# Four recurrent layers with experts between them: where the split of an expert's values, the turn of its rows and the last early receptance stand

## The chip, the cores and the metric

The kernel runs on one core of a Trainium2 chip. The metric is device time in microseconds (us). Three runs of the kernel before gave 802.52, 804.24 and 806.35: a median of 804.24. The engines have these names in the profile: PE is TensorE's matmuls and PEld its weight loads, DVE is VectorE, ACT is ScalarE, POOL is GpSimd, SP is the engine that issues most DMAs.

## What is computed

The input x is 128 sequences of 64 steps of 256 values. Four layers are added to it one after the other, each `x = x + layer(x)`: a gated recurrence (L0), a mixture of experts (L1), a recurrence with one gate (L2) and a plain tanh recurrence (L3). The change lies in L1:

```
xk = x + (xprev - x) * time_maa_k
xr = x + (xprev - x) * time_maa_r
e  = token_id * 5099 % 16                       # the expert of a token
slot = e * 512 + (its place among that expert's tokens), dropped past 512
h  = square(relu(expert_in[e] @ w_key[e]))      # 512x256 @ 256x512
y  = (h @ w_value[e]) gathered back by slot     # 512x512 @ 512x256
out = sigmoid(xr @ w_recept.T) * y
```

All of it is 32-bit floating point.

## The kernel before, in words

The program is written engine by engine: each engine has its own list of instructions, executed in order, and engines wait for each other on semaphores (`wait_ge`). So the order of the calls in each engine's list is the order of its work.

**Three phases.** First come the 64 steps of L0 (`pair_a`). Meanwhile each step's rows xk are turned and scattered by GpSimd to their slots in a DRAM tensor `rows`. Then come the 16 experts, then L2 and L3 together, two steps at a time (`pair_c`), with the gathers of the experts' rows.

**Split products.** A product whose operands are not multiplied in one pass is split: each operand is a high half (ScalarE copies it to the type fp32r) and a low half (VectorE subtracts the high half from the original), and TensorE does three passes: high x high, high x low, low x high. So each split operand costs one ScalarE and one VectorE instruction. In the code they are `high_...` and `low_...`, and all low halves have line 1122.

**An expert**, e, with buffer set u = e % 2:

- its rows (`ein`, 512 rows of 256) are loaded by SP (`load_rows`, lines 344 and 348), turned into two PSUM banks TT, and split into `einr` (`split_in` line 915, `low_in`). Expert 0's rows are turned by TensorE (`turn_first`, line 574); those of the others by VectorE (`turn_in`, line 1347).
- `hidden` (line 585): 24 matmuls in four groups f of six, into two PSUM banks in turn. Group f may start when the Relu of group f - 2 has emptied its bank. For each group ScalarE takes the Relu (line 929), VectorE the square (line 1362), ScalarE the high half (`high_sq`, line 920) and VectorE the low half (`low_sq`).
- `project` (line 597): 48 matmuls, twelve for each f, that wait for that group's low half (`hid_lo`).
- ScalarE copies the result to `yo` (line 950), SP stores it (line 354).

For the experts ahead, the weights come by DMA (`load_kv`, lines 339 and 340) and are split: `high_value`/`low_value` (lines 780 and 1122) for expert e + 1 and `high_key`/`low_key` (lines 773 and 1122) for expert e + 2. Before the change, ScalarE's list in expert e begins with `high_value(e + 1)`, and VectorE's begins with `turn_in(e + 1)` and `low_value(e + 1)` (in expert 0 the turn stands behind the last low half instead). The inputs of the next expert and its key split stand at the end of both lists.

SP's list, for each expert: wait for the splits that free the weight buffer, load the weights of e, wait for the turn of expert e - 1 (it frees `ein`), load the rows of e, wait for and store the output of e - 2. Each waits behind the one before.

**Receptances.** The products of xr with `w_recept` are made for pairs of steps n. The first ten (EARLY = 10) are made around the end of L0 and just ahead of the experts (`early_rec`, line 461; the sigmoid is `early_sig`, line 793), in PSUM banks 6, 4 and 2 in turn, which are also the experts' banks. So TensorE waits for all ten sigmoids (`rec_sig`) before the experts. For pair 10 the difference, the mix, the high and the low half (`deltas` line 1192, `mix_r` line 1187, `high_xr`, `low_xr`) are made during expert 0, and the difference and the mix of pair 11 ahead of expert 1. Their products run right behind the last expert.

Of the kernel before, what the change touches and what calls it, by code (L numbers as in the profile page):

```python
# [58 lines left out]
EARLY = 10  # L59
# [18 lines left out]
def build(nc, x, cond, ids, cmats, mats, smats, vecs, w_key, w_value, out, turned, rows, yrows):  # L78
    with ExitStack() as ctx:
# [348 lines left out]
        def _(pe):  # L428
# [160 lines left out]
            def project(e, u, last=False):  # L589

                pe.wait_ge(value_lo, e + 1)
                wait_past(pe, o_ready, (e - 1) * 2)
                for f in range(FT):
                    pe.wait_ge(hid_lo, e * FT + f + 1)
# [14 lines left out]

            for n in range(5, EARLY):  # L610
                early_rec(n)
            turn_first()
            pe.wait_ge(rec_sig, EARLY)
            experts(0)
# [115 lines left out]
        def _(act):  # L730
# [170 lines left out]
            for n in range(7, EARLY):  # L901
                early_sig(n - 4)
                early_high(n)
            for n in range(EARLY - 4, EARLY):
                early_sig(n)
# [16 lines left out]
            def expert(e, u, sent, ahead, last=False):  # L922
                if not last:

                    high_value(e + 1, 1 - u, sent + u)
                for f in range(FT):
                    act.wait_ge(h_mm, e * FT + f + 1)
                    wait_past(act, sq_ready, e * FT + f - 1)
                    act.activation(hrel[:, f % 2, :], HB[f % 2][:, :], ACT.Relu).then_inc(rel_ready, 1)  # L929
                    if f > 0:  # L930
                        high_sq(e, f - 1)
                high_sq(e, FT - 1)
                if not last:
                    split_in(e + 1)
                if isinstance(e, int) and e == 0:
                    high_xr(EARLY, 0, 0, 1)
                if ahead is not None:
# [9 lines left out]
                for j in range(2):  # L947
                    if last and j == 1:
                        act.wait_ge(o_mm, E)
                    act.activation(yo[:, u, 2 * j:2 * j + 2, :].rearrange("p s d -> p (s d)"),  # L950
                                   OB[2 * u + j][:, :], ACT.Copy).then_inc(o_ready, 1)

            split_in(0)
            high_key(1, 1, 0)
            expert(0, 0, 0, 1)
# [101 lines left out]
        def _(dve):  # L1057
# [292 lines left out]
            def expert(e, u, n, key=True, last=False):  # L1350

                first = isinstance(e, int) and e == 0
                if not (last or first):
                    turn_in(e + 1, 1 - u, n + u)
                if not last:
                    low_value(e + 1, 1 - u)
                for f in range(FT):
                    dve.wait_ge(rel_ready, e * FT + f + 1)
                    if f == 0:
                        wait_past(dve, o_mm, e)  # L1360
                    wait_past(dve, hid_lo, e * FT + f - 1)
                    dve.tensor_tensor(hsq[:, f % 2, :], hrel[:, f % 2, :], hrel[:, f % 2, :], ALU.mult)\  # L1362
                       .then_inc(sq_ready, 1)
                    if f > 0:
                        low_sq(e, f - 1)
                low_sq(e, FT - 1)
                if first:
                    turn_in(1, 1, 0)
                if not last:
                    low_in(e + 1)  # L1370
                if key and not last:
                    low_key(e + 2, u)

            low_in(0)
            deltas(EARLY, 0)
            mix_r(EARLY, 0, 1)
            low_key(1, 1)
            expert(0, 0, 0)
            low_xr(EARLY, 0, 0)
            deltas(EARLY + 1, 0)  # L1380
            mix_r(EARLY + 1, 0, 1)
            expert(1, 1, 0)
            with dve.Fori(1, E // 2 - 1) as i:
                expert(2 * i, 0, i)
                expert(2 * i + 1, 1, i)
            expert(E - 2, 0, E // 2 - 1, key=False)
            expert(E - 1, 1, E // 2 - 1, last=True)

# [97 lines left out]
            n = EARLY + 3  # L1486
# [174 lines left out]
```

## Time and profile before

| | |
|---|---|
| median of the three runs | 804.24 us |
| the profiled execution: time | 805.41 us |
| its span, first to last instruction | 803.70 us |
| mean granted TensorE clock | 0.997 |
| busy: PE / PEld | 771.5 / 742.9 us (96% / 92%) |
| busy: DVE / ACT / POOL | 628.9 / 466.4 / 280.0 us (78% / 58% / 35%) |
| L0 and the early receptances | 0 to about 349 us |
| the 16 experts | about 349 to 537 us |
| L2 and L3 | about 537 to 804 us |

Busy time counts an engine's own instructions. A stretch in which an engine waits for another shows as an idle gap ahead of an instruction, with the one that ended it. The span is that of one execution, and its time is a little longer; neither need be the median. Times in the rows further down count from the start of the span.

### The profile page before, as it was taken

What the parts mean: (1) busy time and instruction counts of PE and PEld (TensorE: products, weight loads), DVE (VectorE), ACT (ScalarE), POOL (GpSimd) and SP (SyncE); (2) the same over time, 40 slices, a digit from 0 to 9 for tenths busy, and PEclk for the clock granted to TensorE, in tenths of its full rate; (3) what the DMA queues carried; (4) which work ended last, traced back from release to release, by engine and by line L of the source; (5) the groups of instructions that cost most, each with busy time, mean ns of one, the idle gap of its engine ahead of it and who ended that gap; (6) DMA issues with size and microseconds to landing.
All of it is one profiled execution on the core that took longest, in us unless ns stands there. A gap on an engine that the chain in (4) does not pass through costs nothing.

```text
span 803.7 us, 18845 instructions
## 1 busy us (share of the span) xinstructions
PE 771.5 (96%) x6182; PEld 742.9 (92%) x6182; DVE 628.9 (78%) x1439; ACT 466.4 (58%) x1070; POOL 280.0 (35%) x296
## 2 busy tenths in 40 slices
PE   8999999999999988988999999997999999999996
PEld 8989999999999878977888898896999999999996
DVE  5877667676667888978888888867988889777772
ACT  5344444444444434656777777754667676666674
POOL 3337555555555545600000000006343434344411
PEclk9999999999999999999999999999999999999998
DMA  9956555663333222246786778513354544455543
GB/s 335 309 142 167 143 138 133 159 212 78 85 82 82 73 69 61 77 131 173 169 209 181 166 176 209 131 53 92 70 111 86 105 91 91 107 119 117 117 79 66
DMA packets 119052, 104.38 MB, mean 130 GB/s; under 512 B 72674, under 2 KB 97769, under 8 KB 118882
## 3 DMA queue, kind: packets, MB, share of 16 engines
q1 hardware_dynamic: 107826, 78.19, 36.2%
q0 software_dynamic: 10608, 24.77, 14.9%
q10 hardware_dynamic: 576, 0.92, 0.3%
q8 instruction: 19, 0.31, 0.2%
q14 instruction: 23, 0.19, 0.1%
HBM read 54.30 MB, written 49.68 MB: 129 GB/s over the span
## 4 chain that ended last, share of the span: by engine, by line
PE 50%; DVE 4%; ACT 1%; issue 1%; DMA 1%; ACTq 0%; DVEq 0%; POOLq 0%
PE bank L461 14%; PE bank L440 14%; PE bank L597 11%; PE bank L585 9%; PE bank L628 2%; DVE wvr L1122 0%; DVE hsq L1362 0%; DMA yrow<-yrows,slot_i 0%; DVE hidr L1122 0%; ACT hidr L920 0%; DVE wkr L1122 0%; DMA yrows<-yo 0%; DVE bank L1347 0%; DVE dx L1192 0%; DVE xsp L1122 0%
## 5 line engine op out<-in xcount | busy, mean ns | idle before, releaser
L440 PE MATMUL bank<-h,wm 128*128 128x128 f32 x2032 | 248.6, 275 | 0.8 <-ACT h L1000 0.8
L440 PEld LDWEIGHTS bank<-h,wm 128*128 128x128 f32 x2032 | 237.5, 192 | 1.4 <-ACT h L1000 1.0
L461 PE MATMUL bank<-xsp,wr_g 128*128 128x256 f32 x1152 | 165.9, 288 | 0.0
L1587 POOL DMA_INDIRECT yrow<-yrows,slot_i x64 | 71.8, 1122 | 224.3 <-DMA yrows<-yo 201.1
L461 PEld LDWEIGHTS bank<-xsp,wr_g 128*128 128x128 f32 x1152 | 143.9, 189 | 0.0
L597 PEld LDWEIGHTS bank<-wvr,hidr 128*128 128x128 f32 x768 | 93.0, 191 | 7.2 <-issue 7.1
L597 PE MATMUL bank<-wvr,hidr 128*128 128x256 f32 x768 | 95.4, 284 | 3.4 <-DVE hidr L1122 3.4
L1538 POOL TENSOR_TENSOR xs<-xs,h 128x256 f32<-128x256 f32 x63 | 46.4, 736 | 144.2 <-DVE h L1289 133.9
L585 PE MATMUL bank<-einr,wkr 128*128 128x512 f32 x384 | 93.4, 396 | 1.7 <-DVE einr L1122 1.2
L585 PEld LDWEIGHTS bank<-einr,wkr 128*128 128x128 f32 x384 | 70.0, 188 | 20.3 <-ACT hrel L929 5.1
L848 ACT ACTIVATE rg<-bank 128x256 f32<-128x256 f32 x63 | 24.2, 384 | 109.7 <-PE bank L440 109.7
L440 PE MATMUL bank<-rg,wm 128*128 128x128 f32 x504 | 67.8, 277 | 9.5 <-DVE rg L1272 9.3
L1596 POOL DMA_DIRECT2D out<-h x31 | 30.2, 974 | 129.4 <-ACT h L1000 117.2
L440 PEld LDWEIGHTS bank<-rg,wm 128*128 128x128 f32 x504 | 61.4, 191 | 12.2 <-DVE rg L1272 12.1
L1550 POOL DMA_INDIRECT rows<-ein,slot_i x64 | 67.5, 1055 | 12.3 <-issue 10.6
L1428 DVE TENSOR_TENSOR gz<-g,xs 128x128 f32<-128x128 f32 x128 | 34.1, 290 | 37.6 <-ACT g L988 37.0
L1272 DVE TENSOR_TENSOR rg<-rg,h 128x128 f32<-128x128 f32 x126 | 37.5, 337 | 32.3 <-ACT rg L848 32.1
L1541 POOL TENSOR_TENSOR dx<-xs 128x256 f32<-128x256 f32 x63 | 60.1, 954 | 4.9
L920 ACT ACTIVATE hidr<-hsq 128x512 fp32r<-128x512 f32 x64 | 40.2, 628 | 25.0 <-DVE hsq L1362 24.8
L461 PE MATMUL bank<-x2s,wr 128*128 128x256 f32 x372 | 51.6, 287 | 1.1 <-DVE x2s L1122 1.1
L832 ACT ACTIVATE bank<-v 128x512 f32<-128x512 f32 x90 | 51.5, 598 | 0.9
L461 PE MATMUL bank<-x3s,wr 128*128 128x256 f32 x372 | 51.5, 287 | 0.1
(137 smaller groups left out, 1248.4 us busy)
## 6 DMA issues: line engine op xcount, KB each, us to landing
rows<-zeros SPq DMA_DIRECT2D x4, 2048.0 KB
wkv<-w_key SPq DMA_DIRECT2D x16, 512.0 KB, 4.6
wkv<-w_value SPq DMA_DIRECT2D x16, 512.0 KB, 6.0
out<-xs SPq DMA_DIRECT2D x31, 256.0 KB, 3.1
out<-h POOLq DMA_DIRECT2D x31, 256.0 KB, 4.3
turned<-quad SPq DMA_DIRECT2D x244, 32.0 KB
ein<-turned SPq DMA_DIRECT2D x61, 128.0 KB, 2.0
ein<-rows SPq DMA_DIRECT2D x60, 128.0 KB, 5.7
```

What stands on the lines that cost most here:

```text
L440: mm = pe.matmul(dst(o), w[:, k, o * P:(o + 1) * P], rhs(k), start=start and o == 0 and k == 0, stop=k == K - 1, skip_group_check=True)
L461: mm = pe.matmul(pair_of(bk)[:, o, :, :], wr_of(m)[:, m % 3, a, k, o * P:(o + 1) * P], rhs(b, k), start=not seeds and (o, k, a, b) == (0, ...
L585: mm = pe.matmul(HB[f % 2][:, :], wkr[:, u, a, k, f * P:(f + 1) * P], einr[:, b, k, :], start=k == 0 and (a, b) == (HI, HI), stop=k == K - ...
L597: mm = pe.matmul(OB[2 * u + s // 2][:, (s % 2) * D:(s % 2 + 1) * D], hidr[:, a, f, s * P:(s + 1) * P], wvr[:, u, b, f, :], start=f == 0 an ...
L832: act.activation(gates[g][q][:, :], v2[:, g, :, :, :].rearrange("p k s b -> p (k s b)"), ACT.Copy)\
L920: act.activation(hidr[:, HI, f, :], hsq[:, f % 2, :], ACT.Copy).then_inc(hid_hi, 1)
L1272: dve.tensor_tensor(rg[:, k, :], rg[:, k, :], hp[:, half(k)], ALU.mult).then_inc(rh_ready, 1)
L1428: dve.tensor_tensor(gz[:, half(k)], g2[:, half(k)], xs[:, bass.ds(t * W + W + k * B, B)], ALU.mult)\
L1538: pool.tensor_tensor(xs[:, at(t)], xs[:, at(t)], h[:, 1 - u, :], ALU.add).then_inc(x1_ready, 1)
L1541: pool.tensor_tensor(dx[:, u, :], xs[:, at(t - 1)], xs[:, at(t)], ALU.subtract).then_inc(dx_ready, 1)
L1550: pool.indirect_dma_start(rows, bass.IndirectOffsetOnAxis(slot_i[:, t:t + 1], axis=0), row[:, u, :], None, bounds_check=last_slot, oob_is_ ...
L1587: pool.indirect_dma_start(yrow[:, u, :], None, yrows, bass.IndirectOffsetOnAxis(slot_i[:, t:t + 1], axis=0), bounds_check=zero_row, oob_is ...
```

## The change

On ScalarE and VectorE the split of the next expert's values moves from the beginning of each expert to its end: `high_value` behind the last `high_sq` and ahead of `split_in`, `low_value` behind `low_in` and ahead of `low_key`. VectorE's `turn_in` moves from the beginning of the expert to between the third and the last `low_sq`, in expert 0 too.

At the start of the experts TensorE turns expert 0's rows ahead of the tenth receptance and no longer waits for the tenth sigmoid there; that wait moves to the value product of expert 1. ScalarE does `split_in(0)` ahead of the tenth sigmoid, behind a wait for the tenth low half. The difference, mix, high and low half of pair 10 and the difference and mix of pair 11 move from expert 0 and 1 to just ahead of the last expert (VectorE) and inside it, behind its first Relu and first square.

```diff
@@ TensorE
                 pe.wait_ge(value_lo, e + 1)
                 wait_past(pe, o_ready, (e - 1) * 2)
+                if isinstance(e, int) and e == 1:
+                    pe.wait_ge(rec_sig, EARLY)
...
-            for n in range(5, EARLY):
+            for n in range(5, EARLY - 1):
                 early_rec(n)
             turn_first()
-            pe.wait_ge(rec_sig, EARLY)
+            early_rec(EARLY - 1)
+            pe.wait_ge(rec_sig, EARLY - 1)
             experts(0)
@@ ScalarE
-            for n in range(EARLY - 4, EARLY):
+            for n in range(EARLY - 4, EARLY - 1):
                 early_sig(n)
...
             def expert(e, u, sent, ahead, last=False):
-                if not last:
-
-                    high_value(e + 1, 1 - u, sent + u)
                 for f in range(FT):
...
                     act.activation(hrel[:, f % 2, :], HB[f % 2][:, :], ACT.Relu).then_inc(rel_ready, 1)
+                    if last and f == 0:
+                        high_xr(EARLY, 1, 0, 1)
                     if f > 0:
                         high_sq(e, f - 1)
                 high_sq(e, FT - 1)
                 if not last:
+                    high_value(e + 1, 1 - u, sent + u)
                     split_in(e + 1)
-                if isinstance(e, int) and e == 0:
-                    high_xr(EARLY, 0, 0, 1)
...
+            act.wait_ge(xr_lo, EARLY)
             split_in(0)
+            early_sig(EARLY - 1)
             high_key(1, 1, 0)
@@ VectorE
             def expert(e, u, n, key=True, last=False):
-                first = isinstance(e, int) and e == 0
-                if not (last or first):
-                    turn_in(e + 1, 1 - u, n + u)
-                if not last:
-                    low_value(e + 1, 1 - u)
                 for f in range(FT):
...
+                    if last and f == 0:
+                        low_xr(EARLY, 1, 0)
                     if f > 0:
                         low_sq(e, f - 1)
+                if not last:
+                    turn_in(e + 1, 1 - u, n + u)
                 low_sq(e, FT - 1)
-                if first:
-                    turn_in(1, 1, 0)
                 if not last:
                     low_in(e + 1)
+                    low_value(e + 1, 1 - u)
                 if key and not last:
                     low_key(e + 2, u)
 
             low_in(0)
-            deltas(EARLY, 0)
-            mix_r(EARLY, 0, 1)
             low_key(1, 1)
             expert(0, 0, 0)
-            low_xr(EARLY, 0, 0)
-            deltas(EARLY + 1, 0)
-            mix_r(EARLY + 1, 0, 1)
             expert(1, 1, 0)
...
             expert(E - 2, 0, E // 2 - 1, key=False)
+            for n, p in ((EARLY, 1), (EARLY + 1, 0)):
+                deltas(n, p)
+                mix_r(n, p, 2)
             expert(E - 1, 1, E // 2 - 1, last=True)
```

## Rows read from the trace of the kernel before

**Rows 1.** Busy time by stretch: experts 4 to 14; expert 15.

```profile
core 0: us, PE busy (x) PEld busy (x) DVE busy (x) ACT busy (x) POOL busy (x), PEclk, DMA share, GB/s
399.73:526.13 126.40, 126.40 (x795) 111.06 (x794) 109.84 (x154) 91.92 (x153) 0.00 (x0) 1.00 0.68 170
...
526.13:537.35 11.22, 11.22 (x75) 10.26 (x74) 7.86 (x13) 6.59 (x12) 0.00 (x0) 1.00 0.14 48
```

**Rows 2.** Timeline of weight loads, experts 0 to 2 (brackets: idle before, what ended it).

```profile
349.49 5.29 PEld L585 LDWEIGHTS bank<-einr,wkr 128*128 128x128 f32 x24 [1.46 <-issue]
355.87 5.81 PEld L597 LDWEIGHTS bank<-wvr,hidr 128*128 128x128 f32 x48 [1.09 <-issue]
361.61 2.60 PEld L585 LDWEIGHTS bank<-einr,wkr 128*128 128x128 f32 x12
...
370.48 5.80 PEld L597 LDWEIGHTS bank<-wvr,hidr 128*128 128x128 f32 x48 [2.74 <-issue]
376.21 2.60 PEld L585 LDWEIGHTS bank<-einr,wkr 128*128 128x128 f32 x12
```

**Rows 3.** Timeline of a middle expert that begins at 422.71.

```profile
422.87 1.32 DVE L1347 STREAM_TRANSPOSE bank<-ein 128x512 f32<-128x512 f32 x2
...
424.00 1.06 ACT L780 ACTIVATE wvr<-wkv 128x1024 fp32r<-128x1024 f32 x1
...
424.95 0.60 ACT L929 ACTIVATE hrel<-bank 128x512 f32<-128x512 f32 x1
425.10 1.23 DVE L1122 TENSOR_TENSOR wvr<-wkv,wvr 128x1024 fp32r<-128x1024 f32 x1 [0.91 <-ACT wvr L780]
...
425.60 2.63 PEld L585 LDWEIGHTS bank<-einr,wkr 128*128 128x128 f32 x12 [0.29 <-ACT hrel L929]
...
426.24 1.29 DVE L1362 TENSOR_TENSOR hsq<-hrel 128x512 f32<-128x512 f32 x2
426.50 1.93 SPq L348 DMA_DIRECT2D ein<-rows  x4
...
427.62 0.69 DVE L1122 TENSOR_TENSOR hidr<-hsq,hidr 128x512 fp32r<-128x512 f32 x1
...
428.43 5.81 PEld L597 LDWEIGHTS bank<-wvr,hidr 128*128 128x128 f32 x48 [0.20 <-issue]
```

**Rows 4.** Timeline of expert 15, which begins at 526.13.

```profile
527.83 0.60 ACT L929 ACTIVATE hrel<-bank 128x512 f32<-128x512 f32 x1 [0.30 <-PE bank L585]
528.46 0.69 DVE L1362 TENSOR_TENSOR hsq<-hrel 128x512 f32<-128x512 f32 x1 [3.40 <-ACT hrel L929]
...
531.49 5.93 PEld L597 LDWEIGHTS bank<-wvr,hidr 128*128 128x128 f32 x48
...
533.23 1.47 DVE L1122 TENSOR_TENSOR hidr<-hsq,hidr 128x512 fp32r<-128x512 f32 x2
...
534.62 0.69 DVE L1192 TENSOR_TENSOR dx_even<-xs 128x512 f32<-128x512 f32 x1
...
535.82 0.88 DVE L1187 SCALAR_TENSOR_TENSOR xr_even<-dx_even,vec,xs 128x256 f32<-128x256 f32 x2
```

**Rows 5.** Timeline of the start of the experts.

```profile
345.70 1.48 PEld L461 LDWEIGHTS bank<-xrs,wr 128*128 128x128 f32 x12
...
347.13 0.90 PEld L574 LDWEIGHTS bank<-ident,ein 128*128 128x128 f32 x8
...
347.50 0.60 ACT L793 ACTIVATE rr_more<-bank 128x512 f32<-128x512 f32 x1 [0.82 <-PE bank L461]
347.99 1.08 ACT L915 ACTIVATE einr<-bank 128x512 fp32r<-128x512 f32 x2
...
348.69 1.29 DVE L1122 TENSOR_TENSOR einr<-bank,einr 128x512 fp32r<-128x512 f32 x2 [3.84 <-ACT einr L915]
```

**Rows 6.** Line 348, the loads of rows of experts 1 to 15 (durations in ns).

```profile
L348 SPq DMA_DIRECT2D ein<-rows x60: 321/342/823, 348.3 to 508.6; - x60
...
  DVE bank L1347: 1.5, 1
...
DMA to landing us min/median/max: 2.4/5.7/7.7
```

**Rows 7.** Line 344, the load of expert 0's rows (durations in ns).

```profile
L344 SPq DMA_DIRECT2D ein<-rows x1: 401/401/401, 341.8 to 341.8; - x1
...
DMA to landing us min/median/max: 4.1/4.1/4.1
```

## The prediction, made before the changed kernel ran

> **What bounds the kernel now.** I read the page's shares first: TensorE is busy in 96% of the span, and the chain that ended last is mostly TensorE. That average hides where the experts differ, so the second view is the table of stretches. From expert 4's first weight load to expert 15's, 11 experts take 126.40 us, 11.49 each. Expert 15 alone takes 11.22, with the same 72 matmuls at the same granted clock of 1.00, the upper of TensorE's two levels (2.4 GHz) [rows 1]. The reader is to see that 11.22 is what TensorE needs when nothing holds it; whatever is above it is wait.
>
> The third view is TensorE's weight loads in order of time, with what stood before them. Experts 0 and 1 are far from 11.22: expert 0 takes 361.61 - 349.49 = 12.12, expert 1 takes 376.21 - 361.61 = 14.60, with idle stretches of 1.09 and 2.74 before their value products [rows 2]. Experts 2 and 3 together take 399.73 - 376.21 = 23.52 [rows 1, 2].
>
> The fourth view is one middle expert, beginning at 422.71. There ScalarE splits the next expert's values (1.06 at 424.00) ahead of the first Relu, which starts at 424.95; TensorE's third group of hidden matmuls must wait for that Relu and loses 0.29 at its weight loads. VectorE does its half of the value split (1.23 at 425.10) ahead of the squares, so the first low half ends at 428.31 and the value product's loads wait 0.20 [rows 3]. Expert 15 has no next expert to prepare: its Relu comes at 527.83 - 526.13 = 1.70 us into the expert instead of 2.24, and there is no gap [rows 1, 4]. So the excess is an ordering matter, on two engines that are not full.
>
> **The change part by part.** I write times as us into an expert, from its first weight load.
>
> *Middle experts, values at the end.* After the change each expert's front has expert 15's order of instructions: Relu at 1.70, first square at 2.33, value product from 5.36; the third low half starts at 7.10 and the next VectorE operation could start 0.61 later, at 7.71 [rows 4]. What is moved must now fit behind it. VectorE: two transposes of the rows, 1.32 together with the next start 0.1 before their end (two squares of 0.69 take 1.29, so operations overlap by 0.09), so 7.71 to 9.03; last low half 8.93 to 9.62; the two low halves of the next input, 1.29 together [rows 3, 5], 9.55 to 10.85; the value low half, 1.23 with the next start after 1.14, 10.8 to 12.0; the key low half, the same size, 12.0 to 13.2. That is 2.0 into the next expert, whose first square is due at 2.33. So VectorE just fits. ScalarE is through with its last square copy before 7.88, where expert 15's last low half starts behind it (533.23 + 1.47 - 0.69): value high half (1.06) to 8.9, two input copies (1.08 [rows 5]) to 10.0, the key high half (of the value's size) to 11.0, free when the next output copy is due. TensorE wants the next input by 11.22 and has both halves by 10.85 plus a semaphore's 0.12 (the gap between 428.31 and 428.43 [rows 3]). It wants the last low half for its 37th load of the value product: 5.36 + 36 x 0.122 (5.93 over 48 loads [rows 4]) = 9.76; it gets it at 9.62 + 0.12 = 9.74. That is no margin at all. I cost it at nothing. Ends: nothing below, since no TensorE work goes; above, 0.24 an expert, taken up as the second case below.
>
> The period then is 11.22. Experts 2 to 13 run in a loop and expert 15 does not; no row separates the loop's turn, so I leave 0.03 for it by choice and take 11.25 (at 0 the sum is 0.4 better, at 0.1 it is 1.0 worse).
>
> *Rows turned later.* SP issues the next loads of rows behind the transposes, so at 9.0 instead of 3.8 (426.50 less 422.71; they go out last of the store, the weights and the rows). What stands behind them in SP's queue is the store of this expert's output, which cannot go before the value product ends at 11.2, and then the next weights: both keep their times. The wait of the weights now includes a value split that ends at 0.8 of the expert in which they go out, before that expert's store, so it delays nothing. Four issues take 1.93 in all [rows 3], the last beginning about 10.6; the rows are wanted at 7.71 + 11.25 = 18.96. That leaves 8.3 for a landing of 5.7 (median) to 7.7 (longest) [rows 6]: hidden.
>
> *Start: first rows turned ahead of the tenth receptance.* The rows of expert 0 are issued at 341.8 and take 4.1 [rows 7]: 345.9. Receptance 8 frees TensorE's loads at 345.70, where receptance 9 (1.48) starts now, so the turn starts at 346.05 instead of 347.13, takes 0.90, and receptance 9 follows from 346.95 to 348.45. The split on ScalarE stands behind the last sigmoid now (347.50, split 347.99); after the change it does not, and comes 0.7 after the turn's start, the low halves 0.7 after that (348.69 against 347.99): 346.75 and 347.45, both in time for TensorE. Expert 0 begins at 348.45, not 349.49 [rows 2, 5]: 1.04 gained. Ends: 0 if the rows are later than their recorded landing, 1.3 if they never hold TensorE.
>
> *Experts 0 and 1.* The receptance work of pair 10 and 11 (a subtraction, two mixes, a high and a low half each) leaves VectorE's queue there. The tenth sigmoid (0.32 behind its last load, as 347.50 stands to 347.18 [rows 5]) and the key split, of the value split's size, stand before expert 0's first Relu: 348.77 + 0.60 + 1.06 gives 350.4, Relu to 351.0, and the third hidden group, the 13th load of 24 in 5.29 [rows 2], wants it at 348.45 + 2.65 = 351.10, so no stall by 0.1. VectorE's key half ends at 351.6, first square 352.25, first low half 353.7; the product is due at 348.45 + 5.36 = 353.81: no stall. So expert 0 costs 11.22 and expert 1 a normal 11.25. The new wait of expert 1's value product on the tenth sigmoid (done at 349.35) is met ten microseconds early.
>
> *Last expert.* The moved receptance work lands ahead of it: behind VectorE's half of expert 15's values, which ends at 0.8 into expert 15 (there is no key to split there), come a subtraction and two mixes, twice. The recorded subtraction takes 0.69 and the two mixes 0.88 [rows 4], so 3.0 to 3.1 in all with the overlaps, until 3.9. The first square slips from 2.33 to 3.8, and one more low half (0.69) stands behind it before the second square. Square to 4.5, receptance low half to 5.1, second square to 5.7, first low half 5.63 to 6.32; TensorE goes on at 6.44 instead of 5.36. The later halves catch up (second at 7.5, wanted at 7.9). Price 1.08. Ends: 0 if it hides, 3.1 if all of it reaches TensorE. The receptances after the experts need these halves at 12.3, long after.
>
> **The sum.** Start -1.04. Experts 0 to 14 take 176.64 now (349.49 to 526.13) and 11.22 + 14 x 11.25 = 168.72 then: -7.92 (experts 0 and 1: 4.25, 2 and 3: 1.02, 4 to 14: 2.65). Last expert +1.08. Together -7.88; behind the experts nothing changes but the start. The profiled execution took 805.41 (span 803.70), 1.17 above the median of 804.24. So 797.5 for such an execution, 796.4 against the median.
>
> **Rivals.**
>
> *VectorE's operations stand end to end* and the last low half is late. The pair rows above speak against it [rows 3]. If behind the third low half (end 7.79, 0.69 behind its start) each had to wait for the end of the last, two transposes of 0.70 and a low half would end at 9.88, TensorE would go on at 10.00 instead of 9.76: 0.24 in each of 15 experts, 3.6. Time: 796.4 + 3.6 = 800.0. Chance 0.14, mostly because the margin is nothing even without it.
> The Trainium skill (VectorE: DVE Perf Modes, The DRAIN you can't avoid) says the next operation does not start until the pipe is empty, some op-duration less 266 ns later. By that rule, as an estimate, squares would start 1.1 us apart and 14 operations would not fit in 11.5 us, so this change would have nowhere to put the values; the trace, with starts 0.6 apart, does not agree.
>
> *Experts 0 and 1 keep their stalls*, because the key and value halves delay the first products from their new place as they did from the old: the change does not do there what it says. Then 4.25 goes: 800.6. Against it is the schedule above; for it, its margins of 0.1. Chance 0.08.
>
> *Slower: the rows come late.* VectorE waits in order for the rows, now with a last low half behind them; today the same wait delays only preparation. One such wait shows: 1.5 us at expert 3, with the longest landing of 7.7 [rows 6]. It decides once landing passes 8.3, and the whole is slower past 8.9 (0.6 x 14 eats the gain). At 9.3 each of 14 experts loses 1.0: 796.4 + 14 = 810. Against it: the weights, which today are issued just ahead of the rows, are then six microseconds ahead. Chance 0.06.
>
> **How the numbers follow.** The forecast has 0.72. Its own range is 794 to 798.5: no price at the last expert (1.08 better) and 1.3 instead of 1.04 at the start give 795.1, less one for the spread of medians (runs go from 802.5 to 806.4); a last expert at 3.1 gives 798.4. The range that takes in the second and third case too is 794.0 to 800.8. About 0.5% (4 us) can be told from no change: faster is below 800.2. Nearly all of the forecast, over half of the second case and a third of the third lie there: 0.82. Same 0.12, slower 0.06.
>
> **What would show it.** In the profile after: the first Relu 1.7 into each expert; no idle before the hidden and value loads of the middle experts; periods of 11.2 to 11.3; expert 0 beginning near 348.5; one stall of about 1 us before expert 15's value product. An idle stretch before the 37th value load points to the second case, a wait of the transposes for rows to the last, and both would make the forecast wrong.

## The result, and the profile after

The changed kernel took 797.70 us (median of five runs, 794.74 to 798.54); the kernel before, run beside it, 806.10 (802.52 to 807.10). The ratio is 0.9891, 95% interval 0.9866 to 0.9916: faster by 1.1%. The forecast was 796.4 with a range of 794.0 to 800.8. It was taken from the first three runs of the kernel before (804.24), so the gain forecast is 7.8; by the medians run side by side the gain is 8.4.

The profiled execution took 794.74 with a span of 793.0. In it every expert from 0 to 13 takes 11.22 us (expert 0: 11.21). Below are the stretches that answer to [rows 1]: experts 4 to 14, then expert 15. 123.61 / 11 is 11.24, against 11.49 before; expert 15 now takes 12.16.

```profile
core 0: us, PE busy (x) PEld busy (x) DVE busy (x) ACT busy (x) POOL busy (x), PEclk, DMA share, GB/s
391.18:514.79 123.61, 123.61 (x794) 112.92 (x793) 107.94 (x155) 93.00 (x153) 0.00 (x0) 1.00 0.61 177
514.79:526.95 12.16, 11.47 (x75) 10.19 (x74) 11.78 (x21) 7.34 (x13) 0.00 (x0) 1.00 0.13 44
```

The weight loads in order of time answer to [rows 2]: the turn, the tenth receptance, experts 0 and 1, and then experts 14 and 15. The idle stretches of 1.09 and 2.74 in experts 0 and 1 are gone; one of 1.09 stands in expert 15. Expert 14 alone has a small one, without a bracket: its first 36 value loads end at 513.23 and the 37th starts at 513.38. It takes 11.41.

```profile
344.05 0.85 PEld L574 LDWEIGHTS bank<-ident,ein 128*128 128x128 f32 x8 [0.22 <-DMA ein<-rows]
344.87 1.48 PEld L461 LDWEIGHTS bank<-xrs,wr 128*128 128x128 f32 x12
346.31 5.31 PEld L585 LDWEIGHTS bank<-einr,wkr 128*128 128x128 f32 x24
351.66 5.94 PEld L599 LDWEIGHTS bank<-wvr,hidr 128*128 128x128 f32 x48
357.52 5.32 PEld L585 LDWEIGHTS bank<-einr,wkr 128*128 128x128 f32 x24
362.88 5.93 PEld L599 LDWEIGHTS bank<-wvr,hidr 128*128 128x128 f32 x48
368.74 5.32 PEld L585 LDWEIGHTS bank<-einr,wkr 128*128 128x128 f32 x24
...
503.38 5.32 PEld L585 LDWEIGHTS bank<-einr,wkr 128*128 128x128 f32 x24
508.74 4.49 PEld L599 LDWEIGHTS bank<-wvr,hidr 128*128 128x128 f32 x36
513.38 1.48 PEld L599 LDWEIGHTS bank<-wvr,hidr 128*128 128x128 f32 x12
514.79 5.32 PEld L585 LDWEIGHTS bank<-einr,wkr 128*128 128x128 f32 x24
521.21 5.82 PEld L599 LDWEIGHTS bank<-wvr,hidr 128*128 128x128 f32 x48 [1.09 <-issue]
```

The next fence is the timeline of a middle expert that begins at 402.40, and answers to [rows 3]. ScalarE has no split ahead of the first Relu now (1.79 into the expert; the copy of the previous expert's output, from 402.80, is done by then), and the third hidden group does not wait. The transposes stand at 7.70, the last low half at 8.92, the value low half at 10.71, and the key low half at 11.83.

```profile
402.40 5.32 PEld L585 LDWEIGHTS bank<-einr,wkr 128*128 128x128 f32 x24
...
404.19 0.60 ACT L929 ACTIVATE hrel<-bank 128x512 f32<-128x512 f32 x1 [0.29 <-PE bank L585]
...
407.76 5.93 PEld L599 LDWEIGHTS bank<-wvr,hidr 128*128 128x128 f32 x48
...
410.10 1.31 DVE L1350 STREAM_TRANSPOSE bank<-ein 128x512 f32<-128x512 f32 x2
410.16 1.04 ACT L783 ACTIVATE wvr<-wkv 128x1024 fp32r<-128x1024 f32 x1
...
411.32 0.67 DVE L1125 TENSOR_TENSOR hidr<-hsq,hidr 128x512 fp32r<-128x512 f32 x1
411.62 2.02 SPq L348 DMA_DIRECT2D ein<-rows  x4
...
413.11 1.20 DVE L1125 TENSOR_TENSOR wvr<-wkv,wvr 128x1024 fp32r<-128x1024 f32 x1
...
414.23 1.21 DVE L1125 TENSOR_TENSOR wkr<-wkv,wkr 128x1024 fp32r<-128x1024 f32 x1
```

VectorE in expert 15, which answers to [rows 4]: the moved receptance work pushes the first square to 518.60, 3.81 into the expert, and the first low half ends at 521.09.

```profile
518.60 0.69 DVE L1360 TENSOR_TENSOR hsq<-hrel 128x512 f32<-128x512 f32 x1
519.20 0.69 DVE L1125 TENSOR_TENSOR xrs<-xr_even,xrs 128x512 fp32r<-128x512 f32 x1
...
519.80 0.69 DVE L1360 TENSOR_TENSOR hsq<-hrel 128x512 f32<-128x512 f32 x1
...
520.40 0.69 DVE L1125 TENSOR_TENSOR hidr<-hsq,hidr 128x512 fp32r<-128x512 f32 x1
```

The loads of rows (line 348, durations in ns) answer to [rows 6]. They land in 2.8 us now (median; 5.7 before), and no engine waits for them.

```profile
L348 SPq DMA_DIRECT2D ein<-rows x60: 321/341/787, 345.2 to 503.0; - x60
...
DMA to landing us min/median/max: 2.3/2.8/4.2
```

Where the 10.67 us between the two profiled executions (805.41 and 794.74) went, in the terms of the sum:

| term | predicted | measured |
|---|---|---|
| start, from the issue of expert 0's rows to its first load | -1.04 | 6.43 - 7.66 = -1.23 |
| experts 0 and 1 | -4.25 | 22.43 - 26.72 = -4.29 |
| experts 2 and 3 | -1.02 | 22.44 - 23.52 = -1.08 |
| experts 4 to 14 | -2.65 | 123.61 - 126.40 = -2.79 |
| expert 15 | +1.08 | 12.16 - 11.22 = +0.94 |
| sum | -7.88 | -8.45 |
| L0, ahead of the change | 0 | 339.88 - 341.83 = -1.95 |
| behind the experts, to the end of the time (1.7 of it outside the span) | 0 | 267.79 - 268.06 = -0.27 |

The -1.95 is no effect of the change but belongs to these two executions: the first 24 matmuls of L0, which the change does not touch, took 5.19 us in the one execution and 3.15 in the other. In the 14 profiled executions of this document, whose L0 is the same, expert 0's rows are issued at 339.45 to 342.54.

### The profile page after: what moved, and what is told of

Its sections match the earlier page's. It is cut to its first block, busy times and chain, and to the rows that moved or that the text cites. A ratio compares the mean times of both kernels' runs of the same rounds, so it can differ in the third digit from the quotient of the medians.

```text
span 793.0 us, 18846 instructions
## 1 busy us (share of the span) xinstructions
PE 765.3 (97%) x6182; PEld 743.1 (94%) x6182; DVE 625.0 (79%) x1439; ACT 467.9 (59%) x1070; POOL 281.3 (35%) x296
## 4 chain that ended last, share of the span: by engine, by line
PE 51%; DVE 4%; issue 1%; DMA 1%; ACT 1%; DVEq 0%; ACTq 0%; POOLq 0%
PE bank L461 14%; PE bank L440 14%; PE bank L599 11%; PE bank L585 10%; PE bank L631 2%; DMA yrow<-yrows,slot_i 0%; DVE hidr L1125 0%; DVE hsq L1360 0%; DVE wvr L1125 0%; DMA yrows<-yo 0%; DVE xsp L1125 0%; DVE xrs L1125 0%; DVE wsrc L1213 0%; ACT h L1003 0%; DVE xs L1421 0%
## 5 line engine op out<-in xcount | busy, mean ns | idle before, releaser
L585 PE MATMUL bank<-einr,wkr 128*128 128x512 f32 x384 | 90.1, 390 | 0.0
L1549 POOL DMA_INDIRECT rows<-ein,slot_i x64 | 67.7, 1057 | 12.2 <-issue 10.8
L1360 DVE TENSOR_TENSOR hsq<-hrel 128x512 f32<-128x512 f32 x64 | 44.2, 692 | 20.1 <-ACT hrel L929 16.9
L991 ACT ACTIVATE g<-bank,vec 128x128 f32<-128x128 f32 x128 | 40.1, 364 | 19.7 <-PE bank L440 19.2
```

The lines of the kernel that those rows point to most:

```text
L585: mm = pe.matmul(HB[f % 2][:, :], wkr[:, u, a, k, f * P:(f + 1) * P], einr[:, b, k, :], start=k == 0 and (a, b) == (HI, HI), stop=k == K - ...
L991: act.activation(g2[:, half(k)], pair_of(banks[q])[:, k, s, :], ACT.Sigmoid, bias=vec[:, V_B2, k:k + 1]).then_inc(g_sig, 1)
L1549: pool.indirect_dma_start(rows, bass.IndirectOffsetOnAxis(slot_i[:, t:t + 1], axis=0), row[:, u, :], None, bounds_check=last_slot, oob_is_ ...
```

## The experiments

Each is the changed kernel with one edit; times are medians, and each ratio is to the kernel before, run beside it on the same chip. "Stage" is the time from the first weight load of expert 0 to the first receptance behind expert 15 in the profiled execution: 187.86 before, 180.64 after. "Behind it" is the rest, to the last instruction: 266.35 before. Runs of one kernel differ by up to 6 us, so the stage shows small differences that the medians do not. Helpers and lines shift by a few numbers between kernels.

| kernel | time | ratio [95%] | stage | behind it |
|---|---|---|---|---|
| after | 797.70 | 0.9891 [0.9866, 0.9916] | 180.64 | 266.1 |
| value_back | 804.81 | 0.9988 [0.9972, 1.0005] | 187.49 | 267.3 |
| high_front | 801.53 | 0.9939 [0.9914, 0.9964] | 184.05 | 267.7 |
| xr_back | 796.94 | 0.9901 [0.9875, 0.9927] | 180.46 | 266.1 |
| start_back | 797.37 | 0.9897 [0.9870, 0.9924] | 180.63 | 266.3 |
| turn_front | 797.19 | 0.9893 [0.9864, 0.9923] | 181.16 | 267.3 |
| turn_last | 796.38 | 0.9901 [0.9870, 0.9931] | 181.03 | 266.2 |
| spread_last | 799.41 | 0.9922 [0.9891, 0.9953] | 179.74 | 270.8 |
| best | 799.39 | 0.9915 [0.9888, 0.9942] | 179.56 | 269.4 |
| best_rec13 | 798.50 | 0.9925 [0.9897, 0.9953] | 179.57 | 268.9 |
| best_warm | 796.16 | 0.9899 [0.9868, 0.9930] | 179.62 | 268.6 |
| after_rec13 | 796.95 | 0.9895 [0.9864, 0.9926] | 180.67 | 267.6 |
| after_warm | 794.99 | 0.9875 [0.9859, 0.9892] | 180.65 | 266.1 |

**value_back**: the value split back at the beginning of the expert, on both engines.

```diff
 ScalarE, VectorE: def expert(...)
+    if not last: high_value(e + 1, ...)     # VectorE: low_value(e + 1, 1 - u)
     for f in range(FT):
...
-        high_value(e + 1, 1 - u, sent + u)  # VectorE: low_value(e + 1, 1 - u)
```

> The changed kernel, with the split of the next expert's values put back to the beginning of each expert on ScalarE and VectorE; the turn of the rows and all else stay changed. Theory (the order of the value split holds up the first Relu and the first square): experts 2 to 13 go from 11.22 back to 11.4 to 11.5 us each, with an idle gap of about 0.3 before the third hidden group and one before the value product; experts 0 and 1 get stalls again, 1 to 2 us; in all 4 to 6 us slower than the changed kernel. Rival (the gain of the middle experts comes from the rows being turned and loaded later): they stay at 11.2 and the total stays within 1 us.

The weight loads of expert 1 in value_back show three waits. The first two are those of [rows 3]. The third, ahead of the 37th value load, is not in the kernel before: the last low half, behind the transposes that still stand ahead of it, now starts 9.53 into the expert (369.82) instead of 8.92.

```profile
360.29 2.60 PEld L585 LDWEIGHTS bank<-einr,wkr 128*128 128x128 f32 x12
363.18 2.61 PEld L585 LDWEIGHTS bank<-einr,wkr 128*128 128x128 f32 x12 [0.29 <-ACT hrel L931]
366.01 4.38 PEld L599 LDWEIGHTS bank<-wvr,hidr 128*128 128x128 f32 x36 [0.21 <-issue]
370.54 1.49 PEld L599 LDWEIGHTS bank<-wvr,hidr 128*128 128x128 f32 x12 [0.16 <-DVE hidr L1126]
371.96 2.60 PEld L585 LDWEIGHTS bank<-einr,wkr 128*128 128x128 f32 x12
```

The periods are 11.67 and 11.76 in turn, above what was expected, and the stage loses 6.85 (4 to 6 expected): 7.79 in experts 0 to 14, while expert 15 is back at 11.22. With the values in front, the rest of the change is worth 0.37 of stage and the start's 1.2. That 0.37 is the net of two things: experts 0 and 1 take 24.02 instead of 26.72 before, and experts 2 to 14 take 152.25 instead of 149.92, with the third wait.

**high_front**: only ScalarE's half back in front.

```diff
 ScalarE: def expert(...)
+    if not last: high_value(e + 1, 1 - u, sent + u)
     for f in range(FT):
...
-        high_value(e + 1, 1 - u, sent + u)
```

> The changed kernel, with the high half of the next values back at the beginning of the expert on ScalarE, and the low half on VectorE left at the end. Theory (two separate stalls, one for each engine): the Relu stall is back, 0.2 to 0.3 ahead of the third hidden group, the stall ahead of the value product is not: 11.4 to 11.5 for each expert, 3 to 4 us slower than the changed kernel in all. First rival (ScalarE's place matters little): 11.22. Second rival (the two moves only work together): 11.7 as with both put back.

Only the wait for the Relu comes back (0.28 to 0.37 in experts 1 to 14, 0.74 in expert 0), the value product waits for nothing; the stage loses 3.41. So the two halves make two separate waits. Their prices do not simply add. Experts 4 to 14 take 11.43 each here, 11.49 in the kernel before, with both halves and the turn in front, and 11.71 in value_back, whose third wait the kernel before does not have. So of the 0.27 that a middle expert lost before, ScalarE's place alone makes 0.21. VectorE's half alone in front was not tried: it subtracts the high half and so cannot come ahead of it.

```profile
405.60 2.60 PEld L585 LDWEIGHTS bank<-einr,wkr 128*128 128x128 f32 x12
408.57 2.60 PEld L585 LDWEIGHTS bank<-einr,wkr 128*128 128x128 f32 x12 [0.37 <-ACT hrel L931]
411.21 5.93 PEld L599 LDWEIGHTS bank<-wvr,hidr 128*128 128x128 f32 x48
```

**xr_back**: the receptance work of pairs 10 and 11 back in experts 0 and 1.

```diff
 VectorE
+deltas(EARLY, 0); mix_r(EARLY, 0, 1)                # ahead of low_key(1, 1)
+low_xr(EARLY, 0, 0); deltas(EARLY + 1, 0); mix_r(EARLY + 1, 0, 1)   # behind expert(0)
-for n, p in ((EARLY, 1), (EARLY + 1, 0)): deltas(n, p); mix_r(n, p, 2)
 ScalarE: high_xr(EARLY, ...) from expert 15 back to the end of expert 0
```

> The changed kernel, with the receptance work of pairs 10 and 11 put back to experts 0 and 1. Theory: expert 0 has VectorE idle for 1.4 us ahead of its key half, so the two mixes there cost at most 0.3; the low half, difference and mixes ahead of expert 1's first square (2.1 us) stall its value product by 1.5 to 2; expert 15 goes from 12.16 to 11.22: in all 0.5 to 1.5 us slower than the changed kernel. Rival (all 4.25 us of experts 0 and 1 were this work): 3 to 3.5 us slower.

Expert 15 is free of its stall (11.22), and expert 1 has one instead and takes 12.17: 0.89 before the product, 0.17 at the 37th load.

```profile
358.25 5.32 PEld L585 LDWEIGHTS bank<-einr,wkr 128*128 128x128 f32 x24
364.46 4.37 PEld L599 LDWEIGHTS bank<-wvr,hidr 128*128 128x128 f32 x36 [0.89 <-issue]
369.01 1.49 PEld L599 LDWEIGHTS bank<-wvr,hidr 128*128 128x128 f32 x12 [0.17 <-DVE hidr L1125]
```

The work costs 0.95 in expert 1 and 0.94 in expert 15; with the values at the end, moving it was worth nothing (180.46 against 180.64).

**start_back**: the turn and `split_in(0)` behind the tenth receptance again, with its sigmoid waited for.

```diff
 TensorE
-early_rec(EARLY - 1)                     # behind turn_first()
-pe.wait_ge(rec_sig, EARLY - 1)
+pe.wait_ge(rec_sig, EARLY)               # early_rec(EARLY - 1) ahead of turn_first()
 ScalarE
-act.wait_ge(xr_lo, EARLY)
 split_in(0)
-early_sig(EARLY - 1)                     # ahead of split_in(0) again
```

> The changed kernel, with expert 0's rows turned behind the tenth receptance again and all ten sigmoids waited for ahead of the experts. Theory: expert 0 begins 1.2 us later counted from the load of its rows (7.6 to 7.7 us behind that load instead of 6.4), and everything behind it moves by the same. Rival (the input of expert 0 comes early enough to absorb it in expert 0's own waits): under 0.4 us.

From the issue of the rows to expert 0 it is 7.67 again (6.43 after): 1.24 for this part, and the wait of 1.46 returns. The stage does not contain it, and the median (797.37) does not show it.

```profile
346.31 0.90 PEld L574 LDWEIGHTS bank<-ident,ein 128*128 128x128 f32 x8
348.67 2.37 PEld L585 LDWEIGHTS bank<-einr,wkr 128*128 128x128 f32 x11 [1.46 <-issue]
```

**turn_front and turn_last**: VectorE's `turn_in` at the beginning of the expert as before (in expert 0 it keeps its new place), or behind the last low half.

```diff
 VectorE: def expert(...)
+    if not (last or first): turn_in(e + 1, 1 - u, n + u)   # turn_front
     for f in range(FT):
...
-    if not last: turn_in(e + 1, 1 - u, n + u)              # both
+    if first: turn_in(1, 1, 0)                             # turn_front
     low_sq(e, FT - 1)
+    if not last: turn_in(e + 1, 1 - u, n + u)              # turn_last
```

> The changed kernel, with the turn of the rows back at the beginning of each expert but the first, the values at the end. Theory: the turn ends about 3.1 into the expert instead of the key half at 2.0, the first square slips from 2.33 to 3.1, its low half to about 5.1, just ahead of the value product's 5.36: 11.22 stays, or up to 0.1 more. Rival (the turn in front holds up the value product as the value split did): 0.3 to 0.6 more for each expert, 4 to 8 us in all.

> The changed kernel, with the turn of the rows behind the last low half instead of between the third and the last. Theory (VectorE only just fits, and what matters is that nothing stands ahead of the squares): last low half at 7.9 to 8.6 into the expert, transposes to 9.8, input halves to 11.2, value 12.3, key 13.5, against a first square due at 11.22 + 2.33 = 13.55: experts 0 to 13 stay at 11.22, and the gap of 0.16 ahead of expert 14's 37th value load goes. Rival (the turn must stand early so that ScalarE's input copy comes in time): 0.3 to 0.7 us more for each expert, 4 us or more in all.

In both the middle experts stay at 11.22. In turn_front expert 1's value product waits 1.22, because VectorE stands 1.17 at the transposes for the rows, and expert 15's waits 0.75; the rows there land in 5.7 again (median). In turn_last expert 14's gap is gone, but expert 15 starts its VectorE work later and waits 1.61 and 0.19. So once the values stand at the end, the turn's place changes the stage by about 0.5 us (181.16 and 181.03 against 180.64).

**spread_last**: pair 11's subtraction, its mixes and pair 10's low half placed between expert 15's later squares, where VectorE has gaps. **best** adds turn_last.

```diff
 VectorE
-for n, p in ((EARLY, 1), (EARLY + 1, 0)): deltas(n, p); mix_r(n, p, 2)
+deltas(EARLY, 1); mix_r(EARLY, 1, 2)
 in expert(15):
-    low_xr(EARLY, 1, 0)                 # behind the first square
+    deltas(EARLY + 1, 0)                # behind the first square
...
+    mix_r(EARLY + 1, 0, 2)              # ahead of the last low half
     low_sq(e, FT - 1)
+    low_xr(EARLY, 1, 0)
```

> The changed kernel, with the receptance work ahead of expert 15 spread inside it: only pair 10's difference and mixes stay ahead of it; pair 11's difference goes behind the first square, its mixes ahead of the last low half, pair 10's low half behind it. Theory (the stall of 1.09 before expert 15's value product is VectorE's queue ahead of the first and second square): the stall goes, expert 15 takes 11.2 to 11.3 instead of 12.16, 0.9 us faster. Rival (the stall comes from ScalarE's copy of pair 10 behind the first Relu, which stays): the stall stays above 0.7.

> The changed kernel with two edits: the receptance work spread inside expert 15, and the turn behind the last low half. Theory: experts take 16 x 11.22 = 179.5 us from expert 0's first load to the last, 1.1 less than the changed kernel's 180.6. What comes behind is open: with the same spread the stretch behind the experts had TensorE at its lower clock for some microseconds (granted 0.61 and 0.66) and took 4.7 us more. If that was chance (the gathers came late in that execution), the median falls to 1 us below the changed kernel's; if it follows from the shorter last expert, the total is 1 to 3 us above it.

Expert 15's stall goes, as the theory had it (0.16 of it is left in best), but not the 0.9 us that it promised: by medians both kernels are 1.7 us slower than the changed one, with intervals that overlap, and in the profiled executions 3 to 5 us are lost behind the stage. The second store of the last outputs takes SP 0.97 to 1.02 us to issue instead of 0.38, the first gather takes GpSimd 2.40 to 2.42 instead of 1.30, and TensorE sits idle for 3.77 before the first turn of gathered rows (2.12 after). Then its granted clock falls. First POOL and PEld of best in the timeline there, then its clock before, during and after the fall (PEclk; 0.50 is 1.2 GHz, TensorE's lower level; columns as in the first table of the result). The profile of spread_last has the same fall, to 0.67 over 5.2 us, behind 3.79 of idle time.

```profile
533.11 2.42 POOL L1589 DMA_INDIRECT yrow<-yrows,slot_i  x1 [192.11 <-DMA yrows<-yo]
...
537.45 0.20 PEld L631 LDWEIGHTS bank<-ident,yrow 128*128 128x128 f32 x2 [3.77 <-issue]
537.62 2.44 PEld L461 LDWEIGHTS bank<-xrs_odd,wr 128*128 128x128 f32 x12
```

```profile
533.88:537.40 3.52, 0.01 (x1) 0.00 (x0) 1.52 (x4) 1.23 (x2) 2.91 (x3) 1.00 0.12 37
537.40:541.50 4.10, 4.02 (x22) 4.05 (x23) 2.10 (x5) 0.60 (x1) 3.00 (x3) 0.58 0.34 96
541.50:545.00 3.50, 3.50 (x34) 3.50 (x33) 1.88 (x6) 1.20 (x4) 1.26 (x2) 1.00 0.25 75
```

**best_rec13 and best_warm** ask whether the idle stretch is the cause: one fills it with a receptance moved up, the other with matmuls that nobody reads.

```diff
 TensorE, first_pair() of best
+receptance(EARLY + 3, 1, REC[1], 2)     # best_rec13
+pe.wait_ge(rec_sig, EARLY + 2)          # best_warm
+keep_warm(20, ident)                    # best_warm
 pe.wait_ge(o_ready, E * 2)
 turn_y(0, 0, 0, 1)
-receptance(EARLY + 3, 1, REC[1], 2)     # best_rec13
```

> The kernel 'best' with one change: TensorE makes receptance 13 ahead of the first turn of gathered rows instead of behind it. In 'best' TensorE was idle for 3.77 us there and its granted clock then fell to 0.50 for about 3 us. Theory A (the idle stretch is what drops the clock): the receptance fills 1.5 us of the idle stretch at full rate, the granted clock stays at 0.95 to 1.00 in the 8 us behind the first turn, and from the last expert's end to the end of the span 268.5 to 269.5 us pass instead of 270.0 to 270.8; time about 797.8. Theory B (the late gathers are the cost, and the fall of the clock has another cause): the gathers are issued as late as in 'best' and the clock falls all the same; time 799 to 799.5. Both expect the issue of the first gather to stay at about 2.4 us, since nothing on that engine changes.

> The kernel 'best' with 20 extra matmuls of 128 columns that nobody reads, ahead of the first turn of gathered rows, where TensorE was idle for 3.77 us; the order of all else is kept. Theory A (idle drops the clock): they take about 2.6 us at full rate and end before the rows land, the granted clock stays at 0.95 to 1.00 behind the first turn, receptance 13 takes 1.5 to 1.7 us instead of 2.7, and 1.5 us are gained: about 797.9. Theory B (another cause): clock and time as in 'best', 799 to 799.5. In both the late first gather (2.4 us of issue) stays.

In best_warm the clock stays at 1.00 (the lines below: the filled stretch, and the 4 us behind it). Its four runs have a mean clock of 0.997 to 0.999 and take 795.95 to 798.16, where four of best's six have 0.991 to 0.995 and take 799.07 to 801.06; best's other two, with 0.997 and 0.999, take 796.34 and 796.44, as best_warm does at its median. Each extra matmul is recorded as two, so they took 4.63 us instead of 2.6, until the first turn and a little past its rows' landing; the first gather took 1.05 to issue there, which was not expected. That gather goes out ahead of the place where best's clock falls, so its time is no effect of the clock, and not all that best_warm gains need be the clock's.

```profile
531.16:535.62 4.46, 4.46 (x42) 4.46 (x41) 1.71 (x4) 1.23 (x2) 3.51 (x4) 1.00 0.31 88
535.62:539.70 4.08, 4.08 (x38) 4.08 (x37) 2.30 (x5) 0.83 (x2) 2.04 (x2) 1.00 0.22 64
```

In best_rec13 the clock holds behind the first turn too, but falls 13 us later, behind an idle stretch of 2.45 that the kernels have there. First the weight load (2.64 where 1.48 is usual), then the clock ahead of it and behind:

```profile
549.34 2.64 PEld L461 LDWEIGHTS bank<-xrs_odd,wr 128*128 128x128 f32 x12 [2.45 <-DVE xrs_odd L1125]
```

```profile
547.00:549.30 2.30, 0.13 (x2) 0.00 (x0) 2.27 (x5) 1.26 (x2) 1.74 (x2) 0.99 0.15 34
549.30:552.00 2.70, 2.66 (x12) 2.66 (x13) 2.08 (x4) 0.00 (x0) 2.09 (x3) 0.50 0.50 171
```

So theory A held at the place that was filled: the clock fell in both profiles with the long idle stretch and in neither where it was filled. These are four executions, and two of best's six runs show no loss although nothing was filled. The second fall takes 1.2 on that receptance alone, part of why 798.50 lies nearer to best than to the 797.8 expected.

**after_rec13**: the same receptance moved up in the changed kernel, by the same lines.

> The changed kernel with one change: receptance 13 ahead of the first turn of gathered rows. There TensorE was idle for 2.12 us and the clock did not fall. The receptance fills 1.5 us of this, but the first turn then comes 0.4 us later, and what follows waits for the second gather and for the first two steps. Theory: within 0.5 us of the changed kernel (796 to 798), since the second gather's landing decides the next turn. Rival: TensorE's list behind it gets shorter by the whole 1.5 us and the time falls to about 796.

796.95, as the theory had it: a wait of 1.01 for the second gather takes the place of the one removed, and this profile too has a fall of the clock, to 0.50, at 549.3 to 552.

**after_warm**: the changed kernel with both idle stretches behind the experts filled.

```diff
 TensorE, first_pair()
+pe.wait_ge(rec_sig, EARLY + 2)
+keep_warm(7, ident)
 pe.wait_ge(o_ready, E * 2)
 turn_y(0, 0, 0, 1)
...
+pe.wait_ge(rec_sig, RA - 1)
+keep_warm(8, ident)
 receptance(RA, 1, REC[1], 2)
```

> The changed kernel with extra matmuls of 128 columns that nobody reads, put into the two idle stretches of TensorE behind the last expert: 7 ahead of the first turn of gathered rows (about 1.6 us into a stretch of 1.9), and 8 ahead of receptance 15 (about 1.9 us into one of 2.4). Theory A (idle stretches are what lets the clock fall behind the experts in some executions of the changed kernel): no fall of the granted clock between the last expert and 560 us, runs with a mean clock of 0.995 become rare, and the median falls from 797.7 to 795.5 to 796.5, since the fastest runs (794.7) had no fall to lose. Theory B (the 4 us between the runs come from the start of the program alone): the median stays at 797 to 798 and clocks of 0.995 stay as common as in the changed kernel, 3 runs of 5.

All four runs have a mean granted clock of 0.998 or 0.999 and lie between 794.35 and 795.68. In the changed kernel three of five have 0.995 and take 797.70 to 798.54; the two with 0.998 take 794.74 and 796.70. The stage is the same (180.65), and the clock is 1.00 from 530 to 560. By its median it is the fastest version here: 1.25% below the kernel before, and 2.7 us below the changed kernel, though the two intervals overlap and the two were not run side by side. This is what theory A expected, but four runs against five do not prove it, and the time ahead of the experts moves by as much from one execution to the next (3.1 us, above).

## Why the prediction was right, and what in it was not

**What bounded the kernel: right.** The excess of an expert over 11.22 was the order of work on ScalarE and VectorE. With the values at the end it is gone but for 0.19 in expert 14 and the price paid in expert 15, and the schedule written down from [rows 3 to 5] holds to about 0.2 us: transposes at 7.70 (7.71 predicted), last low half at 8.92 (8.93), value low half at 10.71 (10.8), key low half at 11.83 (12.0). value_back and high_front show that this place, and not something that moved along with it, makes the gain of the middle experts: with both halves in front it is gone, and ScalarE's half alone costs 3.4 of stage. That VectorE's half held up the product is shown as a wait of its own (0.20 before), but in the kernel before it added only 0.06 an expert (11.49 against 11.43, with the turn in front as well).

**Loop allowance: not needed.** The 0.03 by choice for the loop's turn measured 0.00, worth 0.4 in the sum. The margin of nothing at the 37th value load held in 14 of 15 experts, so costing it at nothing was right by a hair and not by a reason; expert 14 lost 0.19. That idle stretch is the sign that the prediction gave for its second case, but the mechanism of that case is not there: the four operations of 0.69 in expert 15 above start 0.60 apart, before the end of the one ahead. The Trainium skill (VectorE: DVE Perf Modes, The DRAIN you can't avoid) has the next operation wait for an empty pipe, but its section also says, which the prediction left out, that one that is not held starts earlier; the starts 0.60 apart agree with that. In expert 14 the third square starts 5.45 into the expert (508.83) instead of 5.10 (407.50), and what stands behind it is as late; in xr_back and turn_front this gap is not there (11.22). What delays that square is open.

**Experts 0 and 1: the size right, the reason half wrong.** The prediction had their 4.25 come with the receptance work leaving VectorE's queue there. Putting that work back costs expert 1 only 0.95 (xr_back); putting the values back costs the two experts 24.02 - 22.44 = 1.58 (value_back). Before, with both and the old place of the turn, they lost 26.72 - 22.44 = 4.28. So 1.75 of it came only from the combination. The trace of before shows it: in expert 1 the receptance work (from 363.85), the turn and the value half stand one behind the other on VectorE, and the first square comes 6.70 into the expert (368.31), where it comes at 4.02 in xr_back and at 2.34 after the change. No run takes the turn's share out by itself.

```profile
363.85 0.69 DVE L1122 TENSOR_TENSOR xrs<-xr,xrs 128x512 fp32r<-128x512 f32 x1
...
365.97 1.31 DVE L1347 STREAM_TRANSPOSE bank<-ein 128x512 f32<-128x512 f32 x2
...
367.19 1.20 DVE L1122 TENSOR_TENSOR wvr<-wkv,wvr 128x1024 fp32r<-128x1024 f32 x1
...
368.31 1.26 DVE L1362 TENSOR_TENSOR hsq<-hrel 128x512 f32<-128x512 f32 x2
```

And the 0.95 was paid again in expert 15, so with the values at the end this part of the change gained nothing, which the sum could not show because it priced the two places in different terms.

**Last expert: right.** 1.09 of stall against 1.08, in the way described; the expert as a whole takes 12.16 against 12.30, so the price was 0.94: the product begins 1.06 later (6.42 against 5.36), and its 48 loads then take 5.74 until the receptance against 5.86.

**Start: 1.23 against 1.04.** The turn began 4.17 behind the issue of the rows, as predicted (4.22), now held by the rows' landing for 0.22. Turn and receptance together then took 2.26, against 2.40 added up. start_back confirms 1.24.

**Rows: right, and better than thought.** Landing fell from 5.7 to 2.8, and turn_front shows that it is the place in the queue: there the rows go out right behind the weights again, as before, and land in 5.7, while every kernel with the turn late has 2.8 or 2.9. So the slower case had the opposite sign; a wait for rows shows only with the turn in front (1.5 us in all before, 1.2 in turn_front).

**Behind the experts: nothing changed, as assumed, in the profiled execution (-0.27).** What the prediction did not name is TensorE's clock there. The stretch behind the experts takes 266.1 to 266.4 in the profiles where the clock holds (before, after, xr_back, start_back, turn_last, after_warm) and 267.3 to 267.7 where it falls once (value_back, high_front, turn_front, after_rec13), so one fall costs about 1 to 1.6. The runs of the changed kernel with a mean clock of 0.995 lie 3.0 to 3.8 above the fastest, more than one such fall; no trace of one of them exists, so where they lose it is not shown. The kernel before also has runs with a lower mean clock (0.993 to 0.995 and 805.2 to 807.7, against 0.997 to 0.999 and 802.5 to 804.9); where theirs falls no trace here shows.

## What to carry to other kernels

Find the stage's floor in the trace itself: one expert that prepared nothing for the next ran at 11.22, and that told where all others would go if preparation stood behind their own work. Price a piece of moved work at both places with the same ruler; it may merely change the expert that pays. And when an edit removes a stall and the kernel becomes slower, look at what the earlier arrival meets further on, before giving up the idea.

## What the runs showed of the hardware

- **Idle stretches and TensorE's clock.** After 3.77 us of idle time the granted clock was 0.58 over the next 4.1 us (best). Further on, the same idle stretch of 2.44 to 2.45 stands ahead of the same receptance in eleven of the profiled executions: behind it the clock fell to 0.50 in six (value_back, high_front, turn_front, spread_last, best_rec13, after_rec13; the weight load took 2.48 to 2.64) and stayed at 1.00 in five (before, xr_back, start_back, best, best_warm; 1.48). Filled stretches were followed by 1.00 in all four kernels that filled one. The Trainium skill (TensorE: Matmul & The Clock Gate, HAM oscillation) describes the pattern for a kernel that waits for transfers between its bursts, and these runs agree in so far as every fall seen behind the experts stands behind an idle stretch; but the length of that one stretch does not tell whether the clock falls.
- **Loads behind loads.** Four loads of rows that go out right behind the weights on SP's queue land in 5.7 us (median; before and turn_front); issued about six microseconds later they land in 2.8 or 2.9 (the other twelve kernels).
- **Slow issue of the last store and the first gather.** In all four kernels with the spread order the second store took 0.71 to 1.02 to issue (0.38 in all others), and in three of the four the first gather took 2.40 to 2.44 (1.30 in the others, 1.05 in best_warm). What VectorE runs at those moments differs between the two orders; that it is the cause was not tried and stays open.
- **The start of the program.** The first 24 matmuls of L0 took 3.03 us (after_warm) to 5.46 (best) in the profiled executions, 5.19 before and 3.15 after, with a granted clock of 1.00 in the rows. The issue of expert 0's rows moves with it, by up to 3.1 us; why is open.
